# Layers 0 and 3 of a graph network: a lead of two hands, four picks per body, and another bank for the spread row

## What was changed

Layers 0 and 3 now pick four steps of a looped body in place of three. In layers 0 and 3 the weighted rows and the one-hots lie two hands ahead of TensorE in place of one: the weighted rows are packed at their own width in the same tile, and the one-hots of the two further hands go to `wbuf`. In layer 3 the stages that prepare the next body's weights begin one hand earlier, and `factor` two hands later. The spread row lies in bank 4 (before: bank 7 in layer 0, bank 6 in layer 3), and the wait of layer 3 that went with bank 6 is gone.

```diff
-PICKS = {0: 3, 1: 0, 2: 5, 3: 3}
+PICKS = {0: 4, 1: 0, 2: 5, 3: 4}
...
-                spread_src = ps[:, 7 if L == 0 else 6, 0:P]
+                spread_src = ps[:, 4, 0:P]
...
-            LEAD = 2 if L == 1 else 1
+            LEAD = 1 if L == 2 else 2
...
-            row_parts = [weighted[:]] + [t[:, 0:n * ACCW].rearrange("p (s w) -> p s w", w=ACCW) for t, n in spare]
+            narrow = weighted[:].rearrange("p s w -> p (s w)")[:, 0:SLOTS * HAND * W].rearrange("p (s w) -> p s w", w=W) if L in (0, 3) else None
+            row_parts = [narrow] if L in (0, 3) else [weighted[:]] + [t[:, 0:n * ACCW].rearrange("p (s w) -> p s w", w=ACCW) for t, n in spare]
...
-                            last = act.activation(onehot[:, slot + j, :], iota_row[:], ACT.Abs, scale=-1.0, bias=topped[:, s, 0:1])
+                            last = act.activation(hots[slot + j], iota_row[:], ACT.Abs, scale=-1.0, bias=topped[:, s, 0:1])
...
-                        four = onehot[:, slot:slot + HAND, :]
+                        near = slot < DEPTH * HAND
+                        four = onehot[:, slot:slot + HAND, :].rearrange("p s e -> p (s e)") if near else wbuf[:, (slot - DEPTH * HAND) * P:(slot - DEPTH * HAND + HAND) * P]
...
-                            if h == 0:
+                            if h == (2 if L == 3 else 0):
                                 factor(i, q)
...
-                              2: {}, 3: {3: score3, 4: top3, 5: shift3}}
+                              2: {}, 3: {2: score3, 3: top3, 4: shift3}}
...
-                              2: {}, 3: {4: turn_top3, 5: spread3}}
+                              2: {}, 3: {3: turn_top3, 4: spread3}}
...
-                        if L == 3 and h >= 4:
-                            pe.wait_ge(dst_read, i + 2)
```

## What the kernel has to compute

```python
h = jnp.maximum(_layernorm(x), 0.0)
# layer 0: one attention head
h = h * biclique_mask[None, :] @ W.T
s = leaky_relu(h @ attn, 0.01)
score = s[src]
ex = exp(score - segment_max(score, dst)[dst])
a = ex / segment_sum(ex, dst)[dst]
x = x + relu(segment_sum(h[src] * a[:, None], dst))
...
# layer 3: eight heads of 16 features
p = (x @ W_proj).reshape(N, 8, 16)
s = leaky_relu(sum(p * a_src, -1)[src] + sum(p * a_tgt, -1)[tgt], 0.2)
e = exp(s - max(s))
att = e / (segment_sum(e, tgt)[tgt] + 1e-16)
out = segment_sum(p[src] * att[:, :, None], tgt) + (x @ W_skip).reshape(N, 8, 16)
x = x + elu(out.reshape(N, 128))
```

## Where the time went without the edit

| what | value |
|---|---|
| time, median of 3 runs | 4433.76 us (4425.48 to 4434.07) |
| profiled execution, own time | 4439.65 us |
| its span | 4437.9 us |
| mean granted clock of TensorE | 0.834 |
| whole span: TensorE, VectorE, ScalarE, GpSimd busy | 74%, 66%, 52%, 67% |
| layer 0, 300 to 800 us: TensorE, VectorE, ScalarE, GpSimd busy | 374.06, 357.23, 267.69, 377.17 us |
| layer 0, same stretch: granted clock, gathers issued | 0.87, 396 |
| layer 3, 3600 to 4200 us: TensorE, VectorE, ScalarE, GpSimd busy | 479.58, 429.62, 340.99, 455.54 us |
| layer 3, same stretch: granted clock, gathers issued | 0.85, 475 |

### Profiler output for the unedited kernel

The page is one execution under the profiler, slowest core; times in us unless marked ns, Lnnn a source line. Parts: engine busy times, 40 slices in busy tenths (PEclk is TensorE's granted clock), DMA queues, the critical chain, the costliest instruction groups (busy, mean ns, idle before and its releaser), DMA issues. The chain is left out here.

```text
span 4437.9 us, 82362 instructions
## 1 busy us (share of the span) xinstructions
PE 3281.8 (74%) x17437; PEld 2167.0 (49%) x17438; DVE 2917.8 (66%) x7802; ACT 2312.8 (52%) x6562; POOL 2987.4 (67%) x3093
## 2 busy tenths in 40 slices
PE   6477777777267777777774999999965577787885
PEld 6354555555233444343444666666632355555553
DVE  3477777776556666666666777777735576767775
ACT  1255555556156665665664445454544455555555
POOL 4577777775277777777723777777742777777773
PEclk6588888887578888888886999999967788888886
DMA  6243443444232333333321221121121333333333
GB/s 148 80 112 112 112 112 112 111 112 99 59 83 73 83 83 75 81 83 81 84 16 44 53 53 53 53 53 53 53 32 42 83 87 84 84 84 84 88 83 41
DMA packets 163269, 345.50 MB, mean 78 GB/s; under 512 B 57173, under 2 KB 84754, under 8 KB 162615
## 3 DMA queue, kind: packets, MB, share of 16 engines
q0 software_dynamic: 98944, 207.91, 21.4%
q1 hardware_dynamic: 64054, 135.12, 9.2%
HBM read 303.70 MB, written 39.92 MB: 77 GB/s over the span
## 5 line engine op out<-in xcount | busy, mean ns | idle before, releaser
L408 POOL DMA_INDIRECT gath<-table,idx_ring x1404 | 1355.3, 965 | 457.6 <-issue 406.3
L408 POOL DMA_INDIRECT A<-table,idx_ring x1404 | 1351.5, 963 | 428.4 <-issue 409.8
L879 DVE TENSOR_TENSOR A<-A,ps 128x133 f32 (+3 forms) x1664 | 594.8, 357 | 796.5 <-PE ps L1032 314.5
L1032 PE MATMUL ps<-weighted,onehot 128*128 128x133 f32 (+2 forms) x4160 | 856.0, 356 | 170.0 <-DVE onehot L691 139.5
L1006 PE MATMUL ps<-A 128*128 128x384 bf16 (+1 forms) x4800 | 929.5, 348 | 35.5 <-DVE gath L671 17.7
L1032 PEld LDWEIGHTS ps<-weighted,onehot 128*128 128x128 f32 x4160 | 651.2, 214 | 324.4 <-issue 183.1
L654 DVE TENSOR_TENSOR A<-ps,node_no 128x3200 bf16<-128x3200 f32 x194 | 676.9, 3489 | 142.9 <-PE ps L987 142.9
L579 ACT ACTIVATE onehot<-iota_row,topped 128x128 f32<-128x128 f32 x1664 | 530.5, 389 | 355.1 <-PE ps L1032 349.0
L1006 PEld LDWEIGHTS ps<-A 128*128 128x128 bf16 x4800 | 489.8, 103 | 382.4 <-issue 81.1
L253 POOL DMA_INDIRECT gath<-table,idx_step x128 | 136.3, 1065 | 433.6 <-DMA table<-hs 134.4
L614 ACT COPY weighted<-weights 128x20 f32<-128x20 f32 (+2 forms) x520 | 109.5, 211 | 601.2 <-PE ps L1032 598.7
(11 more groups left out here) (417 smaller groups left out, 3958.5 us busy)
## 6 DMA issues: line engine op xcount, KB each, us to landing
A<-hot_rows SPq DMA_DIRECT2D x52, 512.0 KB
dst_hi<-hot_rows SPq DMA_DIRECT2D x52, 512.0 KB
gath<-table,idx_ring POOLq DMA_INDIRECT x1404
A<-table,idx_ring POOLq DMA_INDIRECT x1404
A<-dst_rows SPq DMA_DIRECT2D x26, 512.0 KB
dst_hi<-dst_rows SPq DMA_DIRECT2D x26, 512.0 KB
hot_rows<-A SPq DMA_DIRECT2D x26, 512.0 KB, 2.8
hot_rows<-dst_hi SPq DMA_DIRECT2D x26, 512.0 KB
```

The lines of the kernel that those rows point to most:

```text
L408: pool.indirect_dma_start(ring[q][:, s, 0:width], None, table, bass.IndirectOffsetOnAxis(ap=idx_ring[:, q, s:s + 1], axis=0)).then_inc(row ...
L879: dve.tensor_tensor(a, a, group_sums(h, g), ALU.add).then_inc(flushed, 1)
L1032: mm = pe.matmul(group_sums(h, j // GROUP), hots[s], rhs, start=(j % GROUP == 0), stop=(j % GROUP == GROUP - 1))
```

## Forecast, written ahead of the run

It took GpSimd and VectorE as equally full in layer 0, and TensorE and GpSimd as the limits in layer 3 after the change. 4434 + 58 (layer 0) - 15 (layer 3) gave about 4477 us, range 4395 to 4520.

## Measured

Run time went up by 2.7%.

The kernel became slower: 4553.27 us median (4540.16 to 4561.18) against 4433.91 us, a ratio of 1.0268 with a 95% interval of 1.0252 to 1.0283. The prediction had 4477 us in a range that ended at 4520 us: the direction was right, the size was not.

The account below looks back on a forecast made before the run.

Parts of the forecast that it names:

- VectorE is just as full as GpSimd in layer 0: Layer 0: VectorE, busy 357 of 500 us and idle only on its own latency, limits the body as GpSimd does.
- About 2.6 us a body, 62 us or a little less, of which the sum took 58: Layer 0: loss over 24 bodies from the fourth pick's 3.48 us compare and 0.56 us reduce on VectorE, part hidden.
- let 1.3 us hide: Layer 0: about 1.3 us a body of VectorE's own latency should hide behind the fourth pick's compare.
- The gather saved, 1.25 us a body on GpSimd: The change takes one gather, 1.25 us on GpSimd, out of each of the 24 looped bodies.
- The lead of two takes no work from VectorE: Layer 0: two hands' lead shortens TensorE's 79.8 us wait for one-hots but leaves VectorE's work as it was.
- In layer 3 TensorE and GpSimd then both come near 36 us, and 15 us are gained: Layer 3: with the fourth pick both engines need near 36 us a body, gaining 0.6 us a body, 15 us in all.
- The bank of its own ends TensorE's wait for the target reads, 30.5 us: Layer 3: the spread row's own bank ends TensorE's wait for target reads, 30.5 us, 1.9 us a body.

## Afterwards

### Why the prediction was right in layer 0 and wrong in layer 3

The main cause, shown: the fourth pick. The changed kernel is 119 us slower, and without the fourth pick the rest of the change is worth nothing: with three picks and all else as changed the kernel took 4431.7 us (ratio 0.9996, 0.9984 to 1.0007), with four picks, the lead of one hand and the stages where they were 4539.4 us. The fourth pick costs layer 0 and layer 3 by two different mechanisms. (A body is one pass of a layer's loop, 24 looped ones in a layer; a burst is the matmuls of one pick.)

**VectorE is just as full as GpSimd in layer 0: right.** The prediction read that VectorE's idle time there ends on nothing but itself, so a fourth compare and reduce would add to the body. Layer 0 became 65.0 us longer. A body grew from 36.6 to 39.7 us by the gathers: VectorE's busy time rose from 26.2 to 30.3 us, its idle time fell from 10.5 to 9.4 us. With the fourth compare cut to one block in 25, layer 0 lost 35.5 us of it; with the fourth burst of matmuls cut to two in 25, it lost nothing (1091.9 against 1090.9 us). With both cut, 24.5 us of the 65.0 are left, near the 20 us of VectorE's work that stays for the fourth pick; that these are the same was not tried.

**About 2.6 us a body, 62 us or a little less, of which the sum took 58: a little small.** Measured were 65.0 us, 2.7 us a body. The split was less good than the total: VectorE's busy time rose by 4.1 us and its idle time fell by 1.1 us, where the prediction let 1.3 us hide, and 1.2 us a body of the idle time left are a new wait for TensorE (15.1 us in 12.6 bodies).

**The gather saved, 1.25 us a body on GpSimd: it was worth nothing in the changed kernel.** In layer 0 GpSimd then waits 70.5 us in 500 for weighted rows, in layer 3 64.2 us in 600.

**The lead of two takes no work from VectorE: right**, by the 0.9996 above. TensorE's wait for one-hots in layer 0, 79.8 us before, is gone with the lead of two and three picks; 55.9 us of wait for VectorE's accumulations and 34.9 us for its compares stand there instead.

**In layer 3 TensorE and GpSimd then both come near 36 us, and 15 us are gained: this step failed.** Layer 3 became 39.5 us longer, 36.6 to 38.6 us a body by the gathers. The prediction added up each engine's work and took the largest sum. But what sets the body is a loop through two engines that no engine's sum shows. VectorE makes the next body's score (the step that ends in `last_max`) only behind two compares. TensorE stands at the score's turn (its transpose of `last_max`) until the score is there, and goes through the rest of its body only then, the fourth burst last. VectorE's reduce waits for the end of that burst (15.4 us in 600, a wait that the kernel before does not have), and the next compares come behind it or wait for spread rows that TensorE issues behind the burst. From the turn to the first spread row in the next body TensorE took 17.6 us before, 20.0 us with three picks and the turn one hand earlier, and 23.0 us with the fourth pick, in the mean of the bodies from 3650 to 4250 us; the rest of the body, VectorE's way to the score, took 19.2, 16.6 and 16.3 us. The other edits, the earlier turn among them, only moved time from one leg to the other; the fourth pick added 3.0 us to one and took 0.3 us from the other. Sums could not see it: VectorE was busy 458 of 600 us and TensorE 499.

Two equal cuts on VectorE settle it. The fourth compare, which lies behind the score, cut to one block in 25, left layer 3 at 969.5 us (966.7 with it whole); the third, which lies ahead of the score, cut likewise in layer 3, brought it to 899.2 us. Moving the score and its turn one hand later together changed nothing (969.3 us).

That the loop lets VectorE do nothing ahead of its place is a matter of queues: the Trainium skill, "PSUM — Partial Sum Buffer", section "Engine vs sequencer instructions", says that VectorE's queue is strictly first in, first out. The trace agrees: the score's first step begins as the reduce of its hand ends (3966.94 us), with no wait of its own, behind a compare of 3.49 us that it does not need.

**The bank of its own ends TensorE's wait for the target reads, 30.5 us: the wait went, the time did not.** A wait for the score stands in its place, 65.2 us in 600 in the changed kernel. It is 58.2 us with three picks too, where layer 3 is as short as before (926.9 against 927.2 us): the length of a wait does not say what it costs.

**One test of the loop came out smaller than the loop alone would have it.** The 23 matmuls cut from the fourth burst are some 4 us of TensorE's leg; layer 3 lost 11.2 us, 0.5 us a body, and the leg fell from 23.0 to 21.7 us. Idle time ahead of the target spreads, between which the burst had stood, rose by 1.7 us a body, and the matmuls that were left ran slower (382 ns in place of 364 for one of a pick), at a granted clock of 0.82 in place of 0.90. How much each gave back was not measured apart. With burst and compare both short, layer 3 is still 28.1 us above the kernel before; the spread row and the two matmuls left in TensorE's leg (0.48 + 2 x 0.34 us a body, 28 us in 24 bodies) would fill that, but this was not tried by itself.

### What to carry to other kernels

When several engines are nearly full, look for the loop: follow one value from engine to engine until it comes back to the same place in the next iteration, and see where each engine waits on the way, queue position included; the largest sum of busy time is only a lower bound. Here, taking a gather off one full engine and putting a compare on another was a loss, and a longer look-ahead took away an engine's largest wait and no time, since that engine did not set the pace. Of two equal pieces of work on an engine, the one ahead of the value that another engine waits for cost most of its length (2.8 us a body of 3.2) and the one behind it nothing.

### What the runs showed of the hardware

TensorE's granted clock can give back part of what is saved. Without 23 of the 25 matmuls of the fourth burst it went from 0.90 to 0.82 in layer 3; with the wait for the score shortened it rose to 0.95. The same eight matmuls of a hand take 1.09 us at the upper level (2.4 GHz) and 2.18 us at the lower (1.2 GHz), the latter, in the kernel before at 3993.97 us, after a stretch of target spreads with idle gaps of up to 1.55 us. The Trainium skill, "TensorE: Matmul & The Clock Gate", Part 1, names these two levels and says that the gate goes by how busy the array has been of late; the trace agrees.

VectorE's own latency can be covered: two accumulations in a row stand 0.63 us apart when nothing is ahead of them in the queue, and follow without a gap behind a 3.49 us compare. This is a part of why cutting 3.2 us of compare from a body of layer 0 returned only 1.6 us: 0.6 us came back as VectorE's waits for itself, and 1.1 us as its waits for TensorE.
